# The inverse root of two layer norms: a power of -0.5 on GpSimd in place of ScalarE's root and VectorE's reciprocal

## The edit

Both roots are computed in another way. VectorE writes var + eps to a small tile; GpSimd raises it to the power -0.5 against a constant tile; VectorE makes the same Newton step from there. ScalarE's five root operations are gone, and so are its two others that called for the root's table ahead of time: the first now calls the sine (whose table it loads), the second is removed. On GpSimd the first norm's two powers stand at the head of its program. Of the second norm's, two stand behind the first three weight splits (before the fourth split and the additions of b2), and the third behind the fifth split.

```diff
         def _(act):
             fn = nc.scalar.activation
-            def root(tiles, mv, sd, s_ag, s_sd):
-
-                act.wait_ge(s_ag, tiles.stop)
-                fn(sd[:, tiles], mv[:, 2 * tiles.start:2 * tiles.stop].rearrange("p (i k) -> p i k", k=2)[:, :, 1],
-                   ACT.Sqrt, bias=eps[:, :]).then_inc(s_sd, 1)
...
-            fn(spare[:, :], eps[:, :], ACT.Sqrt)
+            fn(spare[:, :], eps[:, :], ACT.Sin)
             act.wait_ge(fb_set, 1)
             take_layer(0)
-            root(slice(0, HALF), tables["meanvar"], tables["std"], ag_d, sd_d)
             for t in ACT_X[:2]:
                 norm_x(t)
             split_inw(0)
-            root(slice(HALF, NT), tables["meanvar"], tables["std"], ag_d, sd_d)
...
             sine(2)
-            fn(spare[:, :], eps[:, :], ACT.Sqrt)
...
             split_w(EARLY_W)
-            root(slice(0, 2), tables["meanvar2"], tables["std2"], ag2, sd2)
             for t in range(2):
                 split_h(0, t, FIRST_XT[t])
-            root(slice(2, NTT), tables["meanvar2"], tables["std2"], ag2, sd2)
...
-                if n == 0:
-                    root(slice(NTT, NT), tables["meanvar2"], tables["std2"], ag2, sd2)
...
-            def inverse_root(tiles, mv, sd, rs, nw, s_sd, s_rs, turn):
+            def inverse_root(tiles, mv, rs, nw, s_ag, s_rs, turn, powers):
 
                 var = mv[:, 2 * tiles.start:2 * tiles.stop].rearrange("p (i k) -> p i k", k=2)[:, :, 1]
                 r, w = rs[:, tiles], nw[:, tiles]
-                dve.wait_ge(s_sd, turn + 1)
-                v.reciprocal(r, sd[:, tiles]).then_inc(s_rs, 1)
-                dve.wait_ge(s_rs, 4 * turn + 1)
+                dve.wait_ge(s_ag, tiles.stop)
+                v.tensor_scalar(w, var, EPS, None, ALU.add).then_inc(s_rs, 1)
+                dve.wait_ge(pw_d, powers)
                 stt(w, var, EPS, r, ALU.add, ALU.mult).then_inc(s_rs, 1)
...
+            def power(tiles, rs, nw, s_rs, turn):
+
+                pool.wait_ge(s_rs, 4 * turn + 1)
+                tt(rs[:, tiles], nw[:, tiles], minus_half[:, tiles], ALU.pow).then_inc(pw_d, 1)
...
+            g_.memset(minus_half[:, :], -0.5).then_inc(half_set, 1)
             g_.memset(ones16[:, :], SY).then_inc(one_set, 1)
+            pool.wait_ge(half_set, 1)
+            for i in range(2):
+                power_x(i)
             for g in range(NG):
                 product(g)
...
             for i in range(EARLY_W):
                 split_w(i)
+            power_h(0)
+            power_h(1)
             pool.wait_ge(b2_in, 16)
...
             for i in range(EARLY_W + 1, READY_W):
                 split_w(i)
+            power_h(2)
             for e in range(NE):
                 if READY_W + e < NW:
                     split_w(READY_W + e)
```

More of the change, by code:

```diff
@@ L146, in build @@
         tables = {}
-        for name, n in (("consts", P + 5 * NJ + 4), ("t1_scale", NJ), ("t1_bias", NJ), ("f_bias", 3), ("spare", 1), ("stats", NT * 6), ("meanvar", NT * 2), ("std", NT), ("rstd", NT), ("shift", NT),
-                        ("newton", NT), ("stats2", NT * 6), ("meanvar2", NT * 2), ("std2", NT), ("rstd2", NT),
-                        ("newton2", NT), ("eps", 1), ("lg", 64), ("top8", 32), ("above", 64),
+        for name, n in (("consts", P + 5 * NJ + 4), ("t1_scale", NJ), ("t1_bias", NJ), ("f_bias", 3), ("spare", 1), ("stats", NT * 6), ("meanvar", NT * 2), ("rstd", NT), ("shift", NT),
+                        ("newton", NT), ("stats2", NT * 6), ("meanvar2", NT * 2), ("rstd2", NT),
+                        ("newton2", NT), ("eps", 1), ("minus_half", NT), ("lg", 64), ("top8", 32), ("above", 64),
                         ("equal", 64), ("n_above", 4), ("rank", 64), ("pick0", 64), ("pick1", 64), ("b1", NE)):
@@ L167, in build @@
         ident, in_b, short_w, short_b, mlp_v = (consts[:, i:j] for i, j in zip(cuts[:-1], cuts[1:]))
+        minus_half = tables["minus_half"]
         (t1_scale, t1_bias, eps, lg, top8, above, equal, n_above, rank,
@@ L187, in build @@
         eps_d, pad0, tabs = sem("eps_d"), sem("pad0"), sem("tabs")
-        st_d, ag_d, sd_d, rs_d, nm_d, xn_d, go = (sem(n) for n in ("st_d", "ag_d", "sd_d", "rs_d", "nm_d", "xn_d", "go"))
+        st_d, ag_d, pw_d, half_set, rs_d, nm_d, xn_d, go = (sem(n) for n in ("st_d", "ag_d", "pw_d", "half_set", "rs_d", "nm_d", "xn_d", "go"))
         xn_v, fw_in = sem("xn_v"), sem("fw_in")
@@ L207, in build @@
         ob_in, b2_in, xr_b2 = sem("ob_in"), sem("b2_in"), sem("xr_b2")
-        op_mm, x1_d, st2, ag2, sd2, rs2, xn_2 = (sem(n) for n in ("op_mm", "x1_d", "st2", "ag2", "sd2", "rs2", "xn_2"))
+        op_mm, x1_d, st2, ag2, rs2, xn_2 = (sem(n) for n in ("op_mm", "x1_d", "st2", "ag2", "rs2", "xn_2"))
         ht_t, ht_h, ht_l = sem("ht_t"), sem("ht_h"), sem("ht_l")
@@ L929, in root_x @@
                 mean = tables["meanvar"][:, 2 * tiles.start:2 * tiles.stop].rearrange("p (i k) -> p i k", k=2)[:, :, 0]
-                inverse_root(tiles, tables["meanvar"], tables["std"], tables["rstd"], tables["newton"], sd_d, rs_d, turn)
+                inverse_root(tiles, tables["meanvar"], tables["rstd"], tables["newton"], ag_d, rs_d, turn, turn + 1)
                 stt(tables["shift"][:, tiles], mean, -1.0, tables["rstd"][:, tiles], ALU.mult, ALU.mult).then_inc(nm_d, 1)
@@ L1262, in _ @@
                     low_gate(g)
-            st2_t, mv2, sd2_t, rs2_t, nw2 = (tables[n] for n in ("stats2", "meanvar2", "std2", "rstd2", "newton2"))
+            st2_t, mv2, rs2_t, nw2 = (tables[n] for n in ("stats2", "meanvar2", "rstd2", "newton2"))
             def residual(m, t, b):
@@ L1344, in _ @@
             residual(0, 2, OP_BANK[2])
-            inverse_root(first, mv2, sd2_t, rs2_t, nw2, sd2, rs2, 0)
+            inverse_root(first, mv2, rs2_t, nw2, ag2, rs2, 0, 3)
             for t in range(2):
@@ L1356, in _ @@
                 rw_hi[:, :, :].rearrange("p k n -> p (k n)"), ALU.mult, ALU.subtract).then_inc(rw_l, 1)
-            inverse_root(second, mv2, sd2_t, rs2_t, nw2, sd2, rs2, 1)
+            inverse_root(second, mv2, rs2_t, nw2, ag2, rs2, 1, 4)
             for t in range(2, NTT):
@@ L1377, in _ @@
                 if n == 0:
-                    inverse_root(slice(NTT, NT), mv2, sd2_t, rs2_t, nw2, sd2, rs2, 2)
+                    inverse_root(slice(NTT, NT), mv2, rs2_t, nw2, ag2, rs2, 2, 5)
                 if m + 1 < NCH:
@@ L1414, in split_w, with power_x, power_h @@
                 tt(lo, staged(i), hi, ALU.subtract).then_inc(w_l, 1)
+            def power(tiles, rs, nw, s_rs, turn):
+                pool.wait_ge(s_rs, 4 * turn + 1)
+                tt(rs[:, tiles], nw[:, tiles], minus_half[:, tiles], ALU.pow).then_inc(pw_d, 1)
+            def power_x(turn):
+                power(slice(HALF * turn, HALF * (turn + 1)), tables["rstd"], tables["newton"], rs_d, turn)
+            def power_h(turn):
+                power((slice(0, 2), slice(2, NTT), slice(NTT, NT))[turn], tables["rstd2"], tables["newton2"], rs2, turn)
+            g_.memset(minus_half[:, :], -0.5).then_inc(half_set, 1)
             g_.memset(ones16[:, :], SY).then_inc(one_set, 1)
+            pool.wait_ge(half_set, 1)
+            for i in range(2):
+                power_x(i)
             for g in range(NG):
```

## The computation

```python
def _layernorm(x, axis=-1, eps=1e-05):
    m = jnp.mean(x, axis=axis, keepdims=True)
    v = jnp.var(x, axis=axis, keepdims=True)
    return (x - m) / jnp.sqrt(v + eps)
...
x = L0_attn_u                                   # [8, 1024, 512], one batch element per core
x = x + _L0_attn_ref(_layernorm(x, axis=-1), ...)
#   in_w projection to 1536, short convolution of 3 taps, sine filter MLP (3 layers of jnp.sin),
#   long convolution by FFT, gating, out_w projection
x = x + _L0_ffn_ref(_layernorm(x, axis=-1), ...)
#   router of 16 blocks, top 4, x @ w1 + b1, relu, @ w2, + b2
```

## Baseline

| | |
|---|---|
| Time, median of 3 (lowest to highest) | 427.32 us (426.99 to 427.53) |
| Span of the profiled execution, slowest core (the metric's share that lies between its first and last instruction) | 425.0 us |
| Spans of the 8 cores | 413.7 to 425.0 us |
| TensorE busy | 393.5 us (93%) |
| VectorE busy | 330.2 us (78%) |
| ScalarE busy | 166.0 us (39%) |
| GpSimd busy | 89.6 us (21%), 49 instructions |
| Chain that ended last, by engine | PE 76%, DVE 11%, issue 6%, DMA 3%, ACT 2% |

### One profiled run, no edit

The page is one execution under the profiler, slowest core; times in us unless marked ns, Lnnn a source line. Parts: engine busy times, 40 slices in busy tenths (PEclk is TensorE's granted clock), DMA queues, the critical chain, the costliest instruction groups (busy, mean ns, idle before and its releaser), DMA issues.

```text
span 425.0 us, 5915 instructions; the slowest of 8 cores (413.7 to 425.0 us)
## 1 busy us (share of the span) xinstructions
PE 393.5 (93%) x1880; PEld 217.5 (51%) x1880; DVE 330.2 (78%) x498; ACT 166.0 (39%) x203; POOL 89.6 (21%) x49
## 2 busy tenths in 40 slices
PE   1379998799999999999999799999999999999995
PEld 0334456644787658685833365444445444444441
DVE  3784799999804986999999688888878666666667
ACT  2585605324331323172453346666661222222220
POOL 0000002200401954610002860555550000000000
PEclk9999999788888888888878989999999999999999
DMA  7997000000000000220373511333100020000002
GB/s 190 328 285 241 0 0 2 0 0 2 0 0 2 0 2 0 76 74 0 100 202 81 149 51 50 99 101 100 50 0 2 2 99 2 0 1 2 0 2 99
DMA packets 15016, 25.44 MB, mean 60 GB/s; under 512 B 1797, under 2 KB 6021, under 8 KB 14986
## 3 DMA queue, kind: packets, MB, share of 16 engines
q1 hardware_dynamic: 14690, 24.94, 19.4%
q10 hardware_dynamic: 296, 0.12, 0.1%
HBM read 22.96 MB, written 2.10 MB: 59 GB/s over the span
## 4 chain that ended last, share of the span: by engine, by line
PE 76%; DVE 11%; issue 6%; DMA 3%; ACT 2%; SPq 1%; POOL 1%; DVEq 0%; ACTq 0%; POOLq 0%
PE ps L340 19%; PE ps L341 19%; PE ps L342 19%; PE ps L428 12%; DMA inw_f<-in_in_w 3%; DVE xres L1335 1%; PE ps L403 1%; DVE acc_v L979 1%; PE ps L569 1%; SPq L285 1%; DVE ks L987 1%; PE ps L548 1%; PE ps L353 1%; POOL vx L1398 1%; PE ps L549 1%
## 5 line engine op out<-in xcount | busy, mean ns | idle before, releaser
L1335 DVE SCALAR_TENSOR_TENSOR xres<-ps,pick,xres 128x512 f32<-128x512 f32 x128 | 86.8, 742 | 0.0
L428 PE MATMUL ps<-z,fwd 128*128 128x256 f32 x256 | 66.1, 426 | 1.9 <-ACT spec_k L738 1.9
L428 PEld LDWEIGHTS ps<-z,fwd 128*128 128x128 f32 x256 | 55.0, 216 | 12.5 <-issue 3.3
L864 ACT ACTIVATE relu<-ps,b 128x512 f32<-128x512 f32 x32 | 22.0, 687 | 89.2 <-PE ps L342 89.2
L1321 DVE TENSOR_TENSOR hid_lo<-relu,hid_hi 128x512 f16<-128x512 f32 x32 | 24.7, 772 | 41.0 <-ACT hid_hi L867 40.8
L1414 POOL TENSOR_TENSOR w_lo<-wst,w_hi 128x1024 f16<-128x1024 f32 x16 | 36.0, 2257 | 83.0 <-DVE yconv L1188 49.0
L340 PE MATMUL ps<-ht_hi,w_hi 128*128 128x512 f16 (+1 forms) x136 | 49.8, 366 | 0.2 <-DVE ht_lo L1285 0.2
L342 PE MATMUL ps<-ht_hi,w_lo 128*128 128x512 f16 (+1 forms) x136 | 49.8, 366 | 0.0
L341 PE MATMUL ps<-ht_lo,w_hi 128*128 128x512 f16 (+1 forms) x136 | 49.8, 366 | 0.0
L340 PE MATMUL ps<-w_hi,hid_hi 128*128 128x512 f16 x128 | 48.5, 379 | 0.6 <-DVE xres L1335 0.6
L342 PE MATMUL ps<-w_hi,hid_lo 128*128 128x512 f16 x128 | 48.5, 379 | 0.0
(11 more groups left out here) (193 smaller groups left out, 658.6 us busy)
## 6 DMA issues: line engine op xcount, KB each, us to landing
wst<-in_w1t SPq DMA_DIRECT2D x8, 512.0 KB, 4.6
wst<-in_w2t SPq DMA_DIRECT2D x8, 512.0 KB, 4.2
inw_f<-in_in_w SPq DMA_DIRECT2D x3, 1024.0 KB, 13.0
x_sb<-in_x SPq DMA_DIRECT2D x8, 256.0 KB, 7.3
decay<-in_decay SPq DMA_DIRECT2D x1, 2048.0 KB, 24.8
xres<-in_x SPq DMA_DIRECT2D x8, 256.0 KB, 6.3
out<-xres SPq DMA_DIRECT2D x8, 256.0 KB, 2.3
ow<-in_out_w SPq DMA_DIRECT2D x1, 1024.0 KB, 7.1
```

The costliest lines, as they stand in the source:

```text
L428: last = mm(o, fwd[:, at, :], z[tr % 2][:, pos, src, :], start=src == 0, stop=src == 1)
L864: fn(relu[n % 2][:, :], bank(B_HID[n % 3]), ACT.Relu, bias=b1[:, n % NE:n % NE + 1]).then_inc(h_r, 1)
L1335: stt(x1, bank(B_ACC + t), pick[m][:, t * NE + e:t * NE + e + 1], x1, ALU.mult, ALU.add).then_inc(o_d, 1)
```

## Forecast, written ahead of the run

TensorE was taken to set the pace, but to wait at the norms for VectorE's chain of small operations. Exposed round trips summed to about 3.2 us, lifted a little for the first-power risk: 431.0 us, range 428.3 to 437.0.

## Measured

The kernel takes 440.31 us after the change (439.38 to 440.75, 5 runs) against 427.32 us before (426.99 to 428.07, 5 runs): a ratio of 1.03, 95% interval 1.027 to 1.033, so 13 us slower. The prediction said 431.0 us, with a range up to 437.0. Cores and executions come at two levels of the granted clock, so like is set against like: in the two profiles the cores with a mean clock of 0.96 or more took 413.7 and 415.3 us before and 426.0 and 428.1 after, the others 423.7 to 425.0 and 436.4 to 437.8.

A forecast was written before the change was run, and what follows sets the result against it.

The forecast's parts named there:

- the second group's round trip: Second norm, second trip to GpSimd for the power: forecast to cost the same again as the first, 1.1 us.
- GpSimd's delayed weight splits and additions of b2: GpSimd's work placed behind the powers: claimed to have several us of slack, with no cost in the sum.
- The third trip: Second norm's third power, in the feed-forward loop: claimed to add nothing, because VectorE has slack there.
- The reading of the 8.25 us subtraction as a first use: Risk that GpSimd's first power pays 7 us once, about 5 coming through: near 436 us, four chances in ten.
- The power: GpSimd's power of a 128x4 tile: estimated at about 0.9 us, under the 1.30 us of a 512-column operation.
- A round trip: VectorE to GpSimd and back: power 0.9 plus two semaphore hops 0.2, 1.1 us more at the second norm's first trip.
- The first norm's first trip: First norm, first power: claimed hidden in the 1.85 us for which VectorE waits for the weights anyway.
- the removed table load of 1.28 us: Ahead of the first sine: filter layer can start earlier, but the projection needs low parts finished at 25.20 us; gain stops there.
- The opening: First norm's second trip, right before the low parts the projection needs: claimed to cost 0.8 to 1.1 us.
- The claim on the other side: Power takes only some 0.2 us and the earlier filter layer brings TensorE's higher clock sooner: 426.3 us; faster given 0.05.

## Review

### Why the prediction was wrong

It got the direction and missed the size: 431.0 us with a range to 437.0 us was forecast, 440.31 us was measured against 427.32.

**The main cause** is that the new round trips put GpSimd's bulk work next to VectorE's short operations. VectorE's operations with two inputs in SBUF, and its normalization, wait until a GpSimd tensor operation that has started is over: three Newton operations of the second norm on two columns took 2.00, 1.12 and 1.12 us in place of 0.16, two on four columns 2.01 and 1.97. In the profile, 10.2 of 12.8 us arise in these two places; 0.84 of them is the second group's round trip itself, and some 2.3 are the lower TensorE clock behind the waits that the collisions cause. The cause was shown apart from the power: the kernel before, with root and reciprocal untouched and only GpSimd's weight splits and additions held until the reciprocals, took 434.64 us against 428.63. And the change, with GpSimd made to wait for the Newton steps, fell to 434.96 us (ratio 1.0137 to the kernel before, where the change has 1.03), with the third group's collision gone and the second group's moved to the normalizations (3.90 us for two in place of 1.00). The Trainium skill states such a rule ("SBUF — State Buffer", section "Who interferes with whom"): the second pair of VectorE's ports is shared with GpSimd and locked for a whole instruction, and "Whoever issues first gets the shared pair for the whole instruction", while the other blocks; it names VectorE instructions with two SBUF inputs, and tensor_scalar in its two-port modes. The trace agrees in both parts: operations with two SBUF inputs (Newton, comparison, scan) and the normalization waited, while residuals with an input in PSUM (0.64 us) and a reduction with one input (0.22 us) did not. That the port is the reason is the page's word; what the runs show is who waits for whom, and how long.

**The step that failed** was "GpSimd's delayed weight splits and additions of b2 have several us of slack", that is, that starting this work later costs nothing. It asked whether those who need the splits get them in time. They do: after the change none of TensorE's waits in the profile ended with a weight split. It did not ask what VectorE does while they run. Before, GpSimd's fourth split ran right behind the third, from about 239.7 to 241.9 us, beside residuals and statistics of VectorE, which kept their usual 0.64 us each. Behind the power it starts at 251.25 us, the instant at which VectorE wants to go on.

**"The third trip lies in the feed-forward loop, where VectorE has slack"** failed with it. In a block of 5.2 us VectorE is busy for 3.4, which leaves 1.8; the stretch from the third group's first operation to the next low part went from 2.37 to 5.97 us, TensorE waited 3.19 us, and then ran 4 us at a granted clock of 0.57. With GpSimd held back at the second group alone the kernel took 439.26 us, with GpSimd held back at the third group as well 434.96, so this collision costs 4.3 us where zero was forecast. The slack was enough for the trip alone: with the collision gone, the time from the router logits to the last accumulation was 167.9 us, as in the kernel before, whose own stretch held a collision of 1.2 us. It stood in the trace of before at just this place: one Newton operation of 1.38 us among sisters of 0.16, beside a weight split.

**The reading of the 8.25 us subtraction as a first use was wrong.** GpSimd's first subtraction took 8.25 us where the one behind it took 1.30, and the prediction feared that the first power might pay such a cost once. The first power took 1.02 us, as the later ones of its size do, and the subtraction kept its 8.26 us with two powers ahead of it. It fits the same rule from the other side: in the kernel before, VectorE ran operations on SBUF back to back from 136.0 us to 143.3 us, then turned to PSUM, and GpSimd's subtraction ended at 144.5. This was read from the trace and not tested. (The Trainium skill, "GPSIMD Engine Reference", section 2.1, gives approximately 6 us for the first call of a freshly loaded GpSimd kernel; the power in this case shows no such cost.) This risk was given four chances in ten and lifted the forecast, for the wrong reason.

**What held.** The power was estimated at about 0.9 us and took 1.02 us on four columns and 0.70 on two. A round trip added 0.86 us in the second norm's first group, where 1.1 was forecast. The first norm's first trip stayed hidden, as forecast: VectorE's wait for the weights shrank from 1.85 to 0.37 us. That the removed table load of 1.28 us would gain nothing also held: the filter layer came 1.9 us earlier and the projection behind it later.

**What was mis-sized.** The opening, where the first norm's second trip stands right before the low parts of the projection, was put at 0.8 to 1.1 us. With the power in the first norm alone the kernel took 430.61 us against 428.63, so 2.0 us: besides the round trip, TensorE idled 2.79 us ahead of the projection and ran its first 12 matmuls mostly at its 1.2 GHz level, 0.4 us apart. They took 4.4 to 5.1 us over the eight cores, against 3.3 to 4.5 us in the kernel with the old opening and GpSimd held back, on the same chip. That the earlier filter layer, by opening this gap, keeps the clock down is an inference: no run had the later power with the earlier sine left out. The claim on the other side, that the earlier layer brings the higher clock sooner, did not come true.

**The sum.** With the opening at 2.0, the first trip at 0.86, the second group's place at 5.4 and the third's at 4.8 us it is 13.1, against 13.0 measured. That they agree so closely is partly luck: the opening is from a run on another chip, and between the two profiled spans it is 1.8 to the output projection. If nothing collided, the opening and one trip each in the second norm's first two groups would leave 2.0 + 0.86 + 0.86, some 3.7 us, an estimate close to the forecast's own 3.2 (its opening was too small and its trips were too large). Not shown is a kernel with the powers and no collision at all. The best that was run, with GpSimd held back until the second group's normalized tiles and the third group's Newton step, took about 4 us more than the kernel before at the higher clock and 7 us more at the lower, and still met the router's selection. Putting the fourth split back ahead of the powers and the additions between them was not tried.

### What to carry to other kernels

Before moving anything onto GpSimd or changing its order, write down what VectorE does during each of its bulk operations: a 0.16 us operation can cost the rest of a 2.1 us one. A short operation with a duration many times that of its sisters, beside a busy GpSimd, was this collision here and not noise, and adding a wait on GpSimd can make the kernel faster. Slack must be asked for twice: is the result there in time, and who is disturbed at the new time?

### What the runs showed of the hardware that was not expected

- Length is no protection. Two columns or 512, an operation of VectorE that collides waits to the end of GpSimd's: 0.16 became 2.00 us, and two normalizations of 1.00 us together became 3.90.
- The collision is pushed along and not dissolved by a wait: from the Newton step (2.00, 1.12, 1.12 us) to the normalizations (3.90 us) to the selection (1.11, 1.30, 1.91 us), as long as GpSimd has 9 us of work to place.
- A wait of 3 to 5 us on TensorE is paid a second time: granted clock 0.57 for the next 4 us, and eight transposes of 1.94 instead of 1.08 us. Shorter waits did it too: behind 2.28 us in the kernel before, the first group's eight transposes took 1.94 us.
